# Causal attention inside an adaLN block: where the products of a key block stand in TensorE's order, and how its PSUM banks are shared out

**Profiler page.** How to read it: one execution, slowest core, us unless ns; L and a number is a source line. 1 busy time by engine, 2 the same in 40 slices (tenths; PEclk the granted TensorE clock), 3 DMA queues, 4 the chain that set the end, 5 groups by cost and what they waited for, 6 DMA issues and landing times. The chain is left out here.

```text
span 1991.2 us, 30530 instructions
## 1 busy us (share of the span) xinstructions
PE 1823.7 (92%) x9562; PEld 1179.2 (59%) x9562; DVE 1241.0 (62%) x2664; ACT 899.7 (45%) x1742; POOL 801.8 (40%) x724
## 2 busy tenths in 40 slices
PE   7999999699999999999999974989898989898986
PEld 6787878344444444444444433868686868686865
DVE  6646575667777777777777614575656565656664
ACT  3222333145555555555555532454444444444553
POOL 3100000223333333333333331666566656666765
PEclk9999999589999999999999987999999989999998
DMA  7464556724444445444444035102111111111000
GB/s 274 178 214 167 202 199 228 167 59 111 111 111 111 113 116 116 108 110 108 108 109 109 32 94 120 43 17 75 49 44 42 50 50 43 56 35 59 11 22 22
DMA packets 156190, 198.87 MB, mean 100 GB/s; under 512 B 14178, under 2 KB 80738, under 8 KB 155502
## 3 DMA queue, kind: packets, MB, share of 16 engines
q1 hardware_dynamic: 155502, 196.22, 35.0%
q10 hardware_dynamic: 512, 0.53, 0.1%
HBM read 117.52 MB, written 78.66 MB: 99 GB/s over the span
## 5 line engine op out<-in xcount | busy, mean ns | idle before, releaser
L1123 ACT ACTIVATE probsT<-ps_st 128x512 f32<-128x512 f32 (+3 forms) x768 | 347.8, 493 | 328.7 <-PE ps_st L993 284.4
L1542 PE MATMUL bank<-h_part,guT 128*128 128x512 f32 x1408 | 396.0, 404 | 32.9 <-ACT acc L1623 13.5
L1740 DVE SCALAR_TENSOR_TENSOR acc<-bank,gsc,acc 128x512 f32<-128x512 f32 x352 | 263.9, 750 | 205.2 <-ACT acc L1623 141.0
L1151 DVE CUSTOM_DVE_ANT_0 ps_s<-ps_s,lower 128x384 f32<-128x384 f32 (+3 forms) x512 | 246.3, 510 | 153.1 <-PE ps_s L1003 149.6
L1003 PE MATMUL ps_s<-kstack,qstack 96*128 96x512 f32 (+1 forms) x768 | 309.5, 436 | 31.7 <-DMA kstack<-k_hi 13.4
L1542 PEld LDWEIGHTS bank<-h_part,guT 128*128 128x128 f32 x1408 | 266.0, 192 | 113.0 <-DVE acc L1740 23.1
L1551 PE MATMUL ps_y<-dnT,act_part 128*128 128x512 f32 x1056 | 311.6, 408 | 17.4 <-POOL act_part L1469 9.1
L1003 PEld LDWEIGHTS ps_s<-kstack,qstack 96*128 96x128 f32 x768 | 142.6, 197 | 291.1 <-DVE mx L1151 115.6
L1476 POOL TENSOR_TENSOR acc<-acc,second 128x512 f32<-128x512 f32 x176 | 231.8, 1323 | 154.6 <-DVE acc L1740 152.5
L993 PE MATMUL ps_st<-qstack,kstack 98*128 98x512 f32 (+2 forms) x768 | 267.0, 365 | 4.2 <-ACT probsT L1123 4.2
L1551 PEld LDWEIGHTS ps_y<-dnT,act_part 128*128 128x128 f32 x1056 | 203.0, 194 | 71.9 <-POOL act_part L1469 12.6
(11 more groups left out here) (137 smaller groups left out, 1986.8 us busy)
## 6 DMA issues: line engine op xcount, KB each, us to landing
qstack<-q_hi SPq DMA_DIRECT2D x64, 256.0 KB, 4.4
kstack<-k_hi SPq DMA_DIRECT2D x64, 256.0 KB, 5.9
xh<-in_L_attn_x_dram SPq DMA_DIRECT2D x32, 256.0 KB, 4.4
q_hi<-qk_out SPq DMA_DIRECT2D x32, 256.0 KB, 2.0
q_lo<-qk_out SPq DMA_DIRECT2D x32, 256.0 KB, 2.4
k_hi<-qk_out SPq DMA_DIRECT2D x32, 256.0 KB, 2.0
k_lo<-qk_out SPq DMA_DIRECT2D x32, 256.0 KB, 2.3
v_rows<-v_out SPq DMA_DIRECT2D x32, 256.0 KB, 2.0
```

The source lines that it names most:

```text
L1123: act.activation(probsT[blk % RING][:, h, at:HALF], ps_st[u % RING][:, at:HALF], ACT.Exp).then_inc(exp_done, 1)
L1151: ins = dve.tensor_tensor_reduce(row, row, lower[:, HALF - valid:HALF], 1.0, 0.0 if i < QT - 1 else LOWEST, ALU.mult, ALU.max, accum_out=to)
L1542: ins = pe.matmul(span.bank(unit)[:], guT[:, g, o:o + P], h_part[y][:, g, :], start=(y == 0), stop=(y == 1))
L1740: dve.scalar_tensor_tensor(out=a, in0=span.bank(unit)[:], scalar=gsc[:, o:o + 1], in1=a, op0=ALU.mult, op1=ALU.add).then_inc(dve_freed, 1)
```

**Timings so far.**

| | before |
|---|---|
| median of 3 runs (range) | 1993.45 us (1986.07 to 1993.59) |
| profiled execution: time, span | 1992.96 us, 1991.2 us |
| TensorE matmul busy, of the span | 1823.7 us (92%) |
| VectorE, ScalarE, GpSimd busy | 1241.0, 899.7, 801.8 us |
| 800 to 920 us (attention), 120 us: TensorE matmul, VectorE, ScalarE, GpSimd busy | 114.67, 88.92, 66.66, 43.93 us |
| granted TensorE clock in that stretch | 1.00 |

**Computes.**

```python
mod = (_silu(c) @ wmod).reshape(4, 6, 1, -1)          # sa, ca, ga, sb, cb, gb
h = _layernorm(x) * (1 + ca) + sa
q, k, v = [(h @ W).reshape(B, T, 16, 32) for W in (Wq, Wk, Wv)]   # T = 1024
scores = jnp.einsum('bthd,bshd->bhts', q, k) * tril(ones)         # masked scores are 0, not -inf
attn = softmax(scores / T ** 0.5)
x = x + ga * (jnp.einsum('bhts,bshd->bthd', attn, v).reshape(B, T, 512) @ Wo)
h = _layernorm(x) * (1 + cb) + sb
gate, up = split(h @ dequant(gate_up).T)
y = (_silu(gate) * up) @ dequant(down).T
x = x + gb * y / sqrt(mean(y * y) + 1e-6)
```

**Patch.** TensorE's order in a key block becomes: transposed score, row-score unit, and so on for the four heads; then the units that are left; then the four products and the four sums of the block two before, without anything between; then the extra piece, if the block has one. Before, the extra piece stood ahead of the left-over units. Row scores turn over three banks and transposed scores two; TensorE, ScalarE and VectorE count with the new numbers. The same eight banks are in use.

```diff
+            S_BANKS, ST_BANKS = 3, 2
...
-            ps_s = [ps(f"ps_s{i}", [P, HALF], F32) for i in range(2)]
-            ps_st = [ps(f"ps_st{i}", [P, HALF], F32) for i in range(RING)]
+            ps_s = [ps(f"ps_s{i}", [P, HALF], F32) for i in range(S_BANKS)]
+            ps_st = [ps(f"ps_st{i}", [P, HALF], F32) for i in range(ST_BANKS)]
...
-                    wait(pe, exp_done, NST * n + u - RING + 1)
+                    wait(pe, exp_done, NST * n + u - ST_BANKS + 1)
...
-                    wait(pe, unit_read, NU * m + u - 1)
+                    wait(pe, unit_read, NU * m + u - S_BANKS + 1)
...
                         if n >= 0:
-                            transposed_scores(n, blk, 0)
+                            for h in range(GH):
+                                transposed_scores(n, blk, h)
+                                if h < GH - 1:
+                                    next_unit()
+                        while units:
                             next_unit()
-                            transposed_scores(n, blk, 1)
+                        if n >= 0:
                             products(NBLK * n + blk - LAG, sums=False)
-                            next_unit()
-                            transposed_scores(n, blk, 2)
                             products(NBLK * n + blk - LAG, sums=True)
-                            next_unit()
-                            transposed_scores(n, blk, 3)
                         if blk in MISC and (n >= 0 if blk < 2 else n < STEPS - 1):
                             misc(n, MISC[blk])
-                        while units:
-                            next_unit()
```

More of the change, by code:

```diff
@@ L990, in transposed_scores @@
                         pe.wait_ge(max_loaded[half], (n + 1) * NPART * DMA)
-                    wait(pe, exp_done, NST * n + u - RING + 1)
+                    wait(pe, exp_done, NST * n + u - ST_BANKS + 1)
                     at = min(first_query(blk), HALF - 2 * P)
-                    pe.matmul(ps_st[u % RING][:, at:HALF], kstack[n % 2][0:ROWS, h, j * P:(j + 1) * P],
+                    pe.matmul(ps_st[u % ST_BANKS][:, at:HALF], kstack[n % 2][0:ROWS, h, j * P:(j + 1) * P],
                               qstack[n % 2][0:ROWS, h, half * HALF + at:(half + 1) * HALF], start=True, stop=True).then_inc(st_done, 1)
@@ L1000, in row_scores @@
                             pe.wait_ge(loaded[m % 2][u // EARLY], (m // 2 + 1) * 3 * DMA)
-                    wait(pe, unit_read, NU * m + u - 1)
+                    wait(pe, unit_read, NU * m + u - S_BANKS + 1)
                     for a, h in enumerate(heads):
-                        ins = pe.matmul(ps_s[u % 2][:, a * width:(a + 1) * width], qstack[m % 2][0:STACK_K, h, i * P:(i + 1) * P],
+                        ins = pe.matmul(ps_s[(NU * m + u) % S_BANKS][:, a * width:(a + 1) * width], qstack[m % 2][0:STACK_K, h, i * P:(i + 1) * P],
                                         kstack[m % 2][0:STACK_K, h, first:first + width], start=True, stop=True)
@@ L1122, in _ @@
                                 at = first_query(blk)
-                                act.activation(probsT[blk % RING][:, h, at:HALF], ps_st[u % RING][:, at:HALF], ACT.Exp).then_inc(exp_done, 1)
+                                act.activation(probsT[blk % RING][:, h, at:HALF], ps_st[u % ST_BANKS][:, at:HALF], ACT.Exp).then_inc(exp_done, 1)
                         if blk in MISC and (n >= 0 if blk < 2 else n < STEPS - 1):
@@ L1144, in maximum @@
                     dve.wait_ge(s_done, NU * m + u + 1)
-                    s = ps_s[u % 2][:].rearrange("p (a w) -> p a w", a=len(heads))
+                    s = ps_s[(NU * m + u) % S_BANKS][:].rearrange("p (a w) -> p a w", a=len(heads))
                     for a, h in enumerate(heads):
```

**Estimate beforehand.** TensorE's own order was taken to set attention's pace (busy 114.67 of 120 us). With 51 to 73 us saved and 82 us added by ScalarE's latency, the forecast was 2004 us, range 1972 to 2026.

**Outcome.** Run time went up by 4.1%.

After the change the kernel takes 2072.5 us (4 runs, 2071.55 to 2076.88), against 1993.52 us before it (4 runs); the ratio is 1.0412, with a 95% interval of 1.0387 to 1.0437.

What follows compares the result with a forecast made beforehand.

Steps and rivals of the forecast that it cites:

- The joined products: Attention, TensorE: one change of shape in and out saved per block, 0.19 to 0.30 us on 192 blocks, 36 to 58 us.
- the waits for VectorE: Attention, TensorE: the products' read-out wait (10.9 us) and some row-score waits for maxima go, 15 us together.
- The direction: Whole kernel: slightly slower; chances 0.28 faster by over 0.5%, 0.29 within 0.5%, 0.43 slower by over 0.5%.
- The stalls behind the extra pieces: Next block's opening: ScalarE's extra pieces, now after the products, stall TensorE 4.2 us a step, 65 us in 16 steps.
- ordinary blocks: Third transposed score waits for the first one's exponential with two banks: about 0.1 us a block, 17 us.
- The two chained pieces: Two blocks a step: four chained 128-column pieces on ScalarE, 4 x 0.368 us, should stall TensorE some 1.4 us each.
- The pieces that hold the maxima: Among the other four extra pieces on ScalarE, which were put at 0.2 to 0.5 us of stall each.
- The clock: TensorE in attention: the prediction has no term for a change of the granted clock.

**Why the prediction was wrong in size though right in direction.**

Main cause of the 79 us: ScalarE's extra pieces, which the kernel before hid, fall into the opening of the next key block, where TensorE can make only two transposed scores before it needs a bank back. It waits 91.4 us for exponentials (4.2 us before), and these stalls pull its clock down, which costs about another 70 us. The joined products and the waits for VectorE gave back 88 us, so that the waiting alone would have left the time about as it was. Putting just these pieces ahead of the joined products, with the order and the banks of the change otherwise kept, gave 1956.49 us, 116 us less than the change and 35 us less than the kernel before.

- **The direction.** A slower kernel was forecast, at 2004 us, but with a chance of only 0.43, the largest of three. The forecast's own sums are a little loose: 4.2 us a step makes 67 us in 16 steps, not 65, and 82 us added less 51 to 73 us saved gives 2002 to 2024 us, so that 2004 is their low end.
- **The stalls behind the extra pieces: mechanism right.** It was predicted that the third transposed score would wait for ScalarE, some 65 us in all behind the extra pieces and 17 us in ordinary blocks. The waits rose by 87 us, and the ordinary 512-wide block loses 0.38 - 0.24 = 0.14 us, in 6 blocks of 16 steps 13 us, which the profile does not count as waiting. The two chained pieces stall 1.23 and 1.11 us, near the 1.4 predicted.
- **The pieces that hold the maxima: mis-sized.** The four other pieces were put at 0.2 to 0.5 us each. Two of them stall TensorE for 1.66 to 1.70 us in nearly every step, because ScalarE also issues two DMAs there, 1.22 us for the pair. The trace of the kernel before has the same pair, 1.19 us, and the estimate left it out. The other two show no wait.
- **The clock: missing, and the step that failed.** A stall was priced at its own length, and every term at the granted clock of 1.00 that the stretch had before; what a stall does to the clock was put at nothing, without a reason. In the kernel after it is 0.91 from 450 to 1100 us. Filling the stalls with repeated row scores, no useful work, brought it back to 1.00 and the time to 2002.69 us, 70 us less than the change, while the work put in (345 x 0.24 us = 83 us) equalled the waiting taken out (82 us). The clock itself says about the same: over all of attention it is 0.90 of 856.9 us after and 0.99 of 769.4 us before, and with the share of 1 less the clock counted as lost that is an estimate of 86 against 8 us. Without this term the terms below and above add up to 12 us, some 2005 us, near the 2004 us that was predicted. The Trainium skill, "TensorE: Matmul & The Clock Gate", section "A second HAM failure mode: psum-queue depth-cycling", tells of a kernel in which micro-idles between groups of matmuls, with the PSUM queue cycling through banks, make the clock swing between its two levels. The traces here agree: from 850 to 1000 us of the kernel after, stretches of 3 us go from 1.00 down to 0.50 and back, time and again.
- **The joined products: a little more than the top of the estimate.** 0.19 to 0.30 us a block was predicted, 36 to 58 us. For 512 columns the two batches took 2 x 1.00 us before, and each cost 0.09 us ahead and 0.10 behind, 2.38 us; joined they take 1.86 + 0.19 = 2.05 us. 0.33 us x 192 blocks = 63 us. The Trainium skill, "TensorEngine Tiling (Array Packing)", section "Key Properties", says that changing the tiling mode drains TensorE. The 0.09 and 0.10 us on either side of a batch are in keeping with that.
- **The waits for VectorE: larger than forecast.** 15 us were expected to go, of TensorE's waits for VectorE's read-out and maxima; 11.7 + 7.5 + 5.7 = 25 us went.

Together: 87 + 13 + 70 - 63 - 25 = 82 us, against 79 measured. For the kernel with the pieces ahead the same terms give 23 + 13 - 63 - 25 = -52 us, against -35 measured; the other 17 us are not accounted for.

Neither half of the change is the whole cause, and each is slow by itself. The old banks in the new order took 2096.1 us, with 84 us of waits for maxima instead of those for exponentials. The new banks in the old order took 2047.54 us, 56 us more than the kernel before, with 27 us of waits for exponentials and a clock of 0.95. Both together, with the pieces ahead, took 1956.49 us.

**What to carry to other kernels.**

When TensorE is the pace-setter, work that stands between two dependent matmuls is also what hides the other engine's odd jobs: before it is gathered into one run, list everything that the consumer does at that point (DMA issues included) and place the triggers of those jobs ahead of the run, so that it covers them. A stall of one or two microseconds is not to be priced at its own length alone: look at the granted clock behind it.

**What the runs showed that was not expected.**

- Repeating useless matmuls in the stalls made the kernel 70 us faster (2072.5 to 2002.69 us).
- Neither the sum of the stalls nor the length of one tells whether the clock falls. With the banks alone changed, waits for exponentials of 26.9 us in total, most of the long ones of 1.05 to 1.08 us, went with a clock of 0.95 in attention; with the pieces ahead, 27.0 us of them, of 0.9 us and less in the steady steps, went with 1.00. Within the changed kernel one 1.70 us stall left the clock at 1.00 and one of 1.67 us did not; with the banks alone changed, the stall of 1.05 us that ended at 925.21 left it at 1.00 and one of 1.08 us that ended at 975.61 did not. What decides it stays open.
- A DMA issue held ScalarE's queue for 0.58 us or more (64 issues in the kernel after), longer than a 384-column exponential (0.49 us).
